# Two batches to a DRAM line and a double slot; one batch in eight stored by GpSimd as whole lines to an output of its own

## The chip, the core and the metric

The kernel runs on one core of one Trainium2 chip. The core has TensorE (matmuls, PE in the profile, with PEld for its weight loads), VectorE (DVE), ScalarE (ACT), GpSimd (POOL) and SyncE (SP), and 16 DMA engines that serve all its queues. The time is the device time of one execution in microseconds; of the kernel before there are three runs.

## What is computed

For each of 64 batches, x is 512 rows of 512 and the context is 77 rows of 512, both float32:

```python
scores = jnp.einsum('brd,bfd->brf', H_real, H_fake)
weights = jax.nn.softmax(scores, axis=-1)
context = jnp.einsum('brf,bfd->brd', weights, H_fake)
return H_real + context
```

H_real is x (64 x 512 x 512) and H_fake is ctx_1024 (64 x 77 x 512).

## The kernel before

The host lays x and the context out transposed. `xcT` has one block of 128 lines for each batch, a line for each SBUF partition: 308 floats of context (4 chunks x 77 keys) and 2048 of x (4 tiles x 4 chunks x 128 rows), 9424 bytes used of 9472. `outT` has 128 lines of 2048 floats (8192 bytes) for each batch. All 64 batches are worked in a row, in a pipeline three steps deep, with the order of the work on each engine written out by hand and semaphores between them. Slots are reused every `UNROLL` = 8 batches: eight `xc_sb` for inputs and eight `out_sb` for sums.

- **SyncE** loads a batch with one DMA (L178; batch 0 in two parts, L182). The first eight loads go at once. The load of batch n waits (`reload`, L194) until the four chunks of batch n - 8 have been added, since the add is the last reader of its slot. At the end SyncE stores the last two batches chunk by chunk (`store_by_chunk`, L189) and waits for all stores.
- **TensorE**, in step t, turns the context of batch t - 1 (L302), makes the scores of batch t (L292, 64 matmuls; waits for that batch's load, L283), turns the probabilities of t - 1 (L312) and attends for t - 2 (L325, two matmuls per chunk).
- **VectorE** takes the maximum, makes the low parts of the split operands, inverts the sums and adds x to the context of batch t - 2, four chunks (L420). The add of a slot's first chunk waits for the store that last read the slot (L416).
- **ScalarE** exponentiates, copies, and at the end of step t stores batch t - 2 with one DMA (L374), all but the batches n with n mod 8 = 3 (`BY_POOL`).
- **GpSimd** normalises, arranges the context, and three steps later (step t with t mod 8 = 6) stores that one batch in eight. It uses two DMAs, of 126 and of 2 lines, with each line cut into two pieces of 4096 bytes (`HALVES`); for batch 3 they have 120 and 6 lines, and ScalarE stores the other two.

Below, batch numbers count from 0; "the last pair" is batches 62 and 63.

Of the kernel before, what the change touches and what calls it, by code (L numbers as in the profile page):

```python
# [35 lines left out]
F32 = mybir.dt.float32  # L36
# [5 lines left out]
P = 128  # L42
UNROLL = 8
Q = 32
H = 64
DMA = 16
WARM = 8
KEYS = 77
TILES = 4
CHUNKS = 4  # L50
# [2 lines left out]
MANY = 126  # L53
MANY_FIRST = 120
HALVES = 2

class Batch:
# [11 lines left out]
def cross_attention(nc, xcT, outT):  # L70
    B, _, W = xcT.shape
    K, T, C = KEYS, TILES, CHUNKS
    R = T * P
    USED = C * K + T * R
    Z = K - Q
    assert USED <= W
    assert 2 * Q < K < 3 * Q and K + Z <= P and R == C * P
    assert UNROLL % 2 == 0 and C * R * 4 <= 4 * 2048

    PEEL = (B - 1) % UNROLL
# [3 lines left out]
    with ExitStack() as stack:  # L85
# [7 lines left out]
            return stack.enter_context(nc.semaphore(name))  # L93

        xc_sb = [sbuf(f"xc_sb{s}", [P, W]) for s in range(UNROLL)]
        x_sb = [slot[:, C * K:USED].rearrange("p (t c r) -> p t c r", t=T, c=C) for slot in xc_sb]
        ctxT_sb = [slot[:, 0:C * K].rearrange("p (c k) -> p c k", c=C) for slot in xc_sb]

        out_sb = [sbuf(f"out_sb{s}", [P, C * R]) for s in range(UNROLL)]  # L100
        identity = sbuf("identity", [P, P])
        ones = sbuf("ones", [P, 512], F32R)
        neg_max = [sbuf(f"neg_max{s}", [P, T]) for s in range(2)]
# [12 lines left out]
        ctx_ps = psum("ctx_ps", [P, 512])  # L116
        context = [psum(f"context{c}", [P, R]) for c in range(C)]

        x_loaded = [semaphore(f"x_loaded{s}") for s in range(UNROLL)]
        first_rest_loaded = semaphore("first_rest_loaded")  # L120
        stored = [semaphore(f"stored{s}") for s in range(UNROLL)]
# [21 lines left out]
        context_ready = semaphore("context_ready")  # L143
        chunk_added = semaphore("chunk_added")

        assert B % UNROLL == 0 and BY_POOL + 3 < PEEL and BY_POOL < UNROLL - 2

        def lists(b):
            cuts = (0, MANY_FIRST, MANY) if b.offset == BY_POOL else (0, MANY, P)  # L150
            return [slice(n, m) for n, m in zip(cuts, cuts[1:])]

        def stores_of(slot, rounds):
            return rounds * 2 if slot == BY_POOL else rounds

        HALF = C * K + T // 2 * R
# [15 lines left out]

        @block.sync
        def _(sp):
            def load(b):
                if b.offset > 0:
                    sp.dma_start(xc_sb[b.slot][:, 0:USED], xcT[b.index, :, 0:USED]).then_inc(x_loaded[b.slot], DMA)  # L178
                    return

                for part, loaded in ((slice(0, HALF), x_loaded[0]), (slice(HALF, USED), first_rest_loaded)):
                    sp.dma_start(xc_sb[0][:, part], xcT[0, :, part]).then_inc(loaded, DMA)  # L182

            def store_by_chunk(b):

                for c in range(C):
                    sp.wait_ge(chunk_added, b.index * C + c + 1)
                    part = slice(c * R, c * R + R)
                    sp.dma_start(outT[b.index, :, part], out_sb[b.slot][:, part]).then_inc(stored[b.slot], DMA)  # L189
# [7 lines left out]
            for t in range(UNROLL):  # L197
                load(Batch(0, t))

            rounds = B // UNROLL - 1  # L200
            with sp.Fori(0, rounds) as i:
                for u in range(UNROLL):
                    reload(i, UNROLL + u)
            for t in range(UNROLL + rounds * UNROLL, B):
                reload(0, t)

            for t in range(B - 2, B):
                store_by_chunk(Batch(0, t))

            for s in range(UNROLL):  # L210
                by_chunk = s in ((B - 2) % UNROLL, (B - 1) % UNROLL)
                stores = stores_of(s, len(range(s, B, UNROLL))) + (C - 1 if by_chunk else 0)
                sp.wait_ge(stored[s], stores * DMA)
            sp.wait_ge(rest_stored, DMA)

        @block.gpsimd
        def _(pool):
            nc.gpsimd.memset(identity[:], 0.0).then_inc(identity_zeroed, 1)

            pool.wait_ge(identity_zeroed, 1)  # L220
            nc.gpsimd.affine_select(out=identity[:], in_=identity[:], compare_op=ALU.not_equal, fill=1.0,
                                    base=0, pattern=[[-1, P]], channel_multiplier=1).then_inc(identity_ready, 1)

            def arrange_ctx(b):

                cols, source = ctx_cols[b.parity], ctxT_sb[b.slot]
                nc.gpsimd.tensor_copy(cols[:, :, 0:K], source[:])  # L227
                nc.gpsimd.tensor_copy(cols[:, :, K:K + Z], source[:, :, Q:K]).then_inc(ctx_cols_ready, 1)  # L228

            def wait_for_sums(b):  # L230
                if b.offset >= 2:

                    pool.wait_ge(probs_turned, b.index - 1)

                pool.wait_ge(inv_sum_ready, b.index + 1)

            def normalise(b):

                scale = inv_sum[b.parity][:].unsqueeze(2)
                for cols, keys in ((slice(0, K), slice(0, K)), (slice(K, K + Z), slice(Q, K))):  # L240
# [12 lines left out]
            def step(i, t):  # L253

                b = Batch(i, t + 1)
                pool.wait_ge(x_loaded[b.slot], b.round * DMA + DMA)
# [8 lines left out]
            pool.wait_ge(x_loaded[0], DMA)  # L265
            arrange_ctx(Batch(0, 0))
            steps(pool, step, end=B - 1)
            wait_for_sums(Batch(0, B - 1))
            normalise(Batch(0, B - 1))

        @block.tensor
        def _(pe):
# [7 lines left out]
            pe.wait_ge(pads_zeroed, 6)  # L280

            def score(b):
                pe.wait_ge(x_loaded[b.slot], b.round * DMA + DMA)  # L283
# [61 lines left out]
        def _(act):  # L345
# [43 lines left out]
            def step(i, t):  # L389
# [14 lines left out]
        def _(dve):  # L404
# [105 lines left out]
```

## Time and profile before

| | |
|---|---|
| Median of 3 runs | 353.05 us (352.33 to 353.42) |
| Profiled execution, device time | 353.92 us |
| Its span, first to last instruction | 352.1 us |
| TensorE | 96% busy, granted clock 0.997 |
| VectorE, ScalarE, GpSimd | 79%, 76%, 36% busy |
| Moved by DMA | 144.53 MB, 410 GB/s over the span |

The page divides the span into 40 slices and gives for each the busy share of every engine and the bytes moved. The chain of waits is followed back from the last instruction; a row of it has the start, the length and what it was. A DMA queue's row has its packets, its bytes and the share of 16 engines' time that its packets took. Here queue q1 is SyncE's, q10 ScalarE's and q0 GpSimd's. One packet is one contiguous piece, or a four-byte write to a semaphore.

### The profile page before, as it was taken

The numbers are of one execution on the slowest core, as the hardware profiler recorded it, in microseconds if no ns is written. First come the engines' busy times: TensorE is split into PE (matmuls) and PEld (weight loads), VectorE is DVE, ScalarE is ACT, GpSimd is POOL, SyncE is SP. The second block draws the span as 40 slices with busy tenths as digits, with TensorE's granted clock in tenths as the row PEclk, the third lists the DMA queues.
The fourth block names the chain that finished last, engine by engine and source line by source line (L and its number), as shares of the span: only waits on it lengthen the run. The fifth ranks groups of instructions, "written<-read, shape, count | busy, mean of one in ns | idle before, by whom it ended". The sixth has DMA issues, their size and how long they took to land.

```text
span 352.1 us, 13821 instructions
## 1 busy us (share of the span) xinstructions
PE 337.4 (96%) x5128; PEld 292.5 (83%) x5128; DVE 277.6 (79%) x519; ACT 268.2 (76%) x833; POOL 127.8 (36%) x278
## 2 busy tenths in 40 slices
PE   7899999999999999999998999999999999999983
PEld 5788888888888888888887888788888888888862
DVE  2488878788888888877987878878888778878785
ACT  2788778778778877877877778868778778768781
POOL 1442443245234344335424254244433245233240
PEclk9999999999999999999999999999999999999998
DMA  7999999999999999999999999999999999999778
GB/s 298 423 401 422 426 416 384 424 423 428 424 422 428 423 427 425 429 425 425 427 427 425 424 428 423 424 428 424 421 425 420 428 429 420 426 426 417 303 271 329
DMA packets 21092, 144.53 MB, mean 410 GB/s; under 512 B 2774, under 2 KB 2774, under 8 KB 6098
## 3 DMA queue, kind: packets, MB, share of 16 engines
q1 hardware_dynamic: 10512, 79.30, 54.0%
q10 hardware_dynamic: 7780, 56.64, 38.4%
q0 software_dynamic: 2784, 8.38, 6.1%
q8 instruction: 10, 0.16, 0.2%
q14 instruction: 6, 0.05, 0.0%
HBM read 77.20 MB, written 67.11 MB: 410 GB/s over the span
## 4 chain that ended last, share of the span: by engine, by line
PE 51%; DMA 38%; DVE 4%; issue 3%; ACT 2%; SPq 0%; DVEq 0%; ACTq 0%
DMA xc_sb<-xcT 38%; PE scores L292 25%; PE context L325 16%; PE pT_ps L312 6%; PE ctx_ps L302 4%; DVE out_sb L420 3%; ACT exps L385 1%; ACT pT L348 1%; DVE ctx L425 1%; DVE pT L425 0%; SPq L182 0%; DVEq L85 0%; ACTq L85 0%; DVE inv_sum L453 0%; SPq L178 0%
## 5 line engine op out<-in xcount | busy, mean ns | idle before, releaser
L420 DVE TENSOR_TENSOR out_sb<-context,xc_sb 128x512 f32<-128x512 f32 x256 | 164.3, 684 | 0.9
L348 ACT ACTIVATE pT<-pT_ps 96x512 fp32r<-96x512 f32 (+2 forms) x192 | 113.4, 591 | 66.8 <-PE pT_ps L312 64.5
L292 PEld LDWEIGHTS scores<-xc_sb 128*64 128x64 f32 x4096 | 142.3, 136 | 17.8 <-DMA xc_sb<-xcT 11.1
L292 PE MATMUL scores<-xc_sb 128*64 128x77 f32 x4096 | 152.3, 231 | 4.7 <-DMA xc_sb<-xcT 4.2
L242 POOL TENSOR_TENSOR probs<-exps,inv_sum 128x308 f32<-128x308 f32 (+1 forms) x128 | 73.7, 597 | 209.1 <-DVE inv_sum L453 115.3
L325 PE MATMUL context<-pT,ctx 128*128 128x512 f32 x512 | 133.4, 403 | 0.8 <-issue 0.8
L325 PEld LDWEIGHTS context<-pT,ctx 128*128 128x128 f32 x512 | 91.4, 189 | 17.4 <-issue 1.2
L385 ACT ACTIVATE exps<-scores,neg_max 128x77 f32<-128x77 f32 x256 | 78.3, 318 | 6.1 <-DVE neg_max L445 6.1
L445 DVE TENSOR_REDUCE neg_max<-scores 128x4 f32<-128x308 f32 x64 | 30.6, 479 | 60.4 <-PE scores L292 60.4
L348 ACT ACTIVATE ctx<-ctx_ps 128x512 fp32r<-128x512 f32 (+1 forms) x128 | 75.8, 592 | 2.3
L385 ACT ACTIVATION_READ_ACCUMULATOR exps<-scores,neg_max 128x1 f32 x256 | 51.3, 200 | 0.0
L425 DVE TENSOR_TENSOR pT<-pT_ps,pT 77x512 fp32r<-77x512 f32 x64 | 43.4, 677 | 1.1 <-ACT pT L348 1.0
L425 DVE TENSOR_TENSOR ctx<-ctx_ps,ctx 77x512 fp32r<-77x512 f32 x64 | 43.3, 677 | 0.7 <-ACT ctx L348 0.6
L312 PE MATMUL pT_ps<-identity,probs 128*128 128x128 f32 x256 | 41.9, 286 | 2.0 <-DVE pT L425 2.0
L302 PEld LDWEIGHTS ctx_ps<-identity,ctx_cols 128*128 128x128 f32 x256 | 31.5, 140 | 9.2 <-issue 0.9
L302 PE MATMUL ctx_ps<-identity,ctx_cols 128*128 128x128 f32 x256 | 38.4, 272 | 0.7 <-DVE ctx L425 0.7
L312 PEld LDWEIGHTS pT_ps<-identity,probs 128*128 128x128 f32 x256 | 26.7, 140 | 7.7 <-POOL probs L242 1.9
L227 POOL COPY ctx_cols<-xc_sb 128x308 f32<-128x308 f32 x64 | 28.5, 446 | 3.4 <-DMA xc_sb<-xcT 3.4
L228 POOL COPY ctx_cols<-xc_sb 128x180 f32<-128x180 f32 x64 | 21.6, 338 | 0.0
L453 DVE RECIPROCAL inv_sum<-row_sum 128x4 f32<-128x4 f32 x64 | 11.4, 178 | 6.4 <-ACT exps L385 2.7
L250 POOL DMA_DIRECT2D outT<-out_sb x16 | 11.2, 704 | 0.0
L276 PE MATMUL context<-ones 128*128 128x512 f32 x8 | 3.8, 648 | 1.6 <-DVE ones L406 1.6
(12 smaller groups left out, 6.4 us busy)
## 6 DMA issues: line engine op xcount, KB each, us to landing
xc_sb<-xcT SPq DMA_DIRECT2D x63, 1178.0 KB, 24.3
outT<-out_sb ACTq DMA_DIRECT2D x54, 1024.0 KB, 12.2
outT<-out_sb POOLq DMA_DIRECT2D x7, 1008.0 KB, 18.4
outT<-out_sb SPq DMA_DIRECT2D x8, 256.0 KB, 2.9
outT<-out_sb POOLq DMA_DIRECT2D x1, 960.0 KB, 18.5
xc_sb<-xcT SPq DMA_DIRECT2D x1, 666.0 KB, 4.0
xc_sb<-xcT SPq DMA_DIRECT2D x1, 512.0 KB, 4.9
outT<-out_sb POOLq DMA_DIRECT2D x7, 16.0 KB, 19.6
```

What stands on the lines that cost most here:

```text
L227: nc.gpsimd.tensor_copy(cols[:, :, 0:K], source[:])
L228: nc.gpsimd.tensor_copy(cols[:, :, K:K + Z], source[:, :, Q:K]).then_inc(ctx_cols_ready, 1)
L242: last = nc.gpsimd.tensor_tensor(probs[b.parity][:, :, cols], source, scale.to_broadcast(list(source.shape)), ALU.mult)
L292: last = nc.tensor.matmul(tiles(scores[b.parity])[h, t, :], x_sb[b.slot][:, t, c, h], ctxT_sb[b.slot][:, c, :], start=(c == 0), stop=(c == ...
L302: last = nc.tensor.transpose(ctx_ps[:, c * P:(c + 1) * P], ctx_cols[b.parity][:, c, :], identity[:])
L312: last = nc.tensor.transpose(pT_ps[:, t * P:(t + 1) * P], probs[b.parity][:, t, :], identity[:])
L325: last = nc.tensor.matmul(context[c][:], ctx[b.parity][n][:, c * P:(c + 1) * P], pT[b.parity][n][:], start=(n == 0), stop=(n == 1))
L348: return nc.scalar.activation(out, in_, ACT.Copy)
L385: last = nc.scalar.activation(exps[s][:, r, :], tiles(scores[s])[:, r, :], ACT.Exp, bias=neg_max[s][:, r:r + 1], accum_out=row_sum[s][:, r ...
L420: nc.vector.tensor_tensor(out, context[c][:].rearrange("p (t r) -> p t r", t=T), x_sb[b.slot][:, :, c, :], ALU.add).then_inc(chunk_added, 1)
L425: return nc.vector.tensor_tensor(out, value, high.bitcast(F32), ALU.subtract)
L445: nc.vector.tensor_reduce(neg_max[b.parity][:], tiles(scores[b.parity]), AX.X, ALU.max, negate=True).then_inc(neg_max_ready, 1)
```

## The change

`xcT` becomes 32 blocks of 128 lines: a line holds the context and x of two batches behind one another, 18848 bytes used of 18944. SBUF has four double slots `pair_sb` in place of eight single ones, and four `sums_sb` in place of eight `out_sb`. `outT` has lines of 16384 bytes, two batches each.

Batches 0 to 5 are still loaded one by one (`SINGLES` = 6), from and to halves of the double lines; from batch 6 on one DMA loads two. It waits until the second batch of the pair that held the slot has been added. ScalarE stores pairs, one DMA at the end of every odd step, except in the pair that holds a `BY_POOL` batch, where it stores the first batch alone. GpSimd stores batches 11, 19, ... 59 into another output, `outP`, of 14 groups of nine lines with a gap of one line between groups: 126 lines as whole lines of 8192 bytes, and the last two lines, in halves, into the gaps of two groups. Batch 3 goes to `outT` as 120, 6 and 2 lines, as before. VectorE's wait for a free slot of sums comes at the first batch of a pair alone, for the pair's store and for GpSimd's.

```diff
-        xc_sb = [sbuf(f"xc_sb{s}", [P, W]) for s in range(UNROLL)]
-        out_sb = [sbuf(f"out_sb{s}", [P, C * R]) for s in range(UNROLL)]
+        pair_sb = [sbuf(f"pair_sb{s}", [P, W]) for s in range(UNROLL // 2)]
+        ONE = USED // 2
+        BOTH = [slice(n * ONE, n * ONE + ONE) for n in range(2)]
+        X = [slice(n * N, n * N + N) for n in range(2)]
+        sums_sb = [sbuf(f"sums_sb{s}", [P, 2 * N]) for s in range(UNROLL // 2)]
+        out_sb = [sums_sb[s // 2][:, X[s % 2]] for s in range(UNROLL)]
...
+        def wait_for_load(engine, b):
+            if b.offset == 0:
+                engine.wait_ge(first_loaded, DMA)
+            elif b.offset < SINGLES:
+                engine.wait_ge(single_loaded[b.offset], DMA)
+            elif b.offset >= SINGLES:
+                rounds = b.round if b.slot < SINGLES else b.round + 1
+                engine.wait_ge(pair_loaded[b.slot // 2], rounds * DMA)
...
+            def load_singles():
+                for part, loaded in ((slice(0, HALF), first_loaded), (slice(HALF, ONE), first_rest_loaded)):
+                    sp.dma_start(pair_sb[0][:, part], xcT[0, :, part]).then_inc(loaded, DMA)
+                for n in range(1, SINGLES):
+                    part = BOTH[n % 2]
+                    sp.dma_start(pair_sb[n // 2][:, part], xcT[n // 2, :, part]).then_inc(single_loaded[n], DMA)
             def load(b):
-                    sp.dma_start(xc_sb[b.slot][:, 0:USED], xcT[b.index, :, 0:USED]).then_inc(x_loaded[b.slot], DMA)
+                slot = b.slot // 2
+                sp.dma_start(pair_sb[slot][:, 0:USED], xcT[b.pair, :, 0:USED]).then_inc(pair_loaded[slot], DMA)
             def reload(i, t):
-                sp.wait_ge(chunk_added, (b.index - UNROLL) * C + C)
+                sp.wait_ge(chunk_added, (b.index + 1 - UNROLL) * C + C)
                 load(b)
...
             def store(b):          # GpSimd
                 pool.wait_ge(chunk_added, b.index * C + C)
-                for lines in lists(b):
-                    nc.gpsimd.dma_start(outT[b.index, lines], out_sb[b.slot][lines],
-                                        max_dma_last_dim=C * R * 4 // HALVES).then_inc(stored[b.slot], DMA)
+                sums = sums_sb[b.slot // 2]
+                if b.offset == BY_POOL:
+                    for lines in lists():
+                        nc.gpsimd.dma_start(outT[b.pair, lines, X[1]], sums[lines, X[1]],
+                                            max_dma_last_dim=N * 4 // HALVES).then_inc(pool_stored, DMA)
+                    return
+                nc.gpsimd.dma_start(outP[b.round, :, 0:MANY // GROUPS], sums[0:MANY, X[1]]).then_inc(pool_stored, DMA)
+                nc.gpsimd.dma_start(outP[b.round, 0:P - MANY, MANY // GROUPS], sums[MANY:P, X[1]],
+                                    max_dma_last_dim=N * 4 // HALVES).then_inc(pool_stored, DMA)
...
             def store(b):          # ScalarE
                 act.wait_ge(chunk_added, b.index * C + C)
-                lines = slice(MANY if b.offset == BY_POOL else 0, P)
-                act.dma_start(outT[b.index, lines], out_sb[b.slot][lines]).then_inc(
-                    rest_stored if b.offset == BY_POOL else stored[b.slot], DMA)
+                cols = X[0] if b.slot == BY_POOL else slice(0, 2 * N)
+                act.dma_start(outT[b.pair, :, cols], sums_sb[b.slot // 2][:, cols]).then_inc(
+                    pair_stored[b.slot // 2], DMA)
+                if b.offset == BY_POOL:
+                    rest = slice(MANY, P)
+                    act.dma_start(outT[b.pair, rest, X[1]], sums_sb[b.slot // 2][rest, X[1]]).then_inc(rest_stored, DMA)
...
-                if t >= 2 and (t == BY_POOL + 2 or t % UNROLL != BY_POOL + 2):
+                if t >= 3 and t % 2:
                     store(Batch(i, t - 2))
...
             def add(b, c):
                 dve.wait_ge(context_ready, b.index * C + c + 1)
-                if b.offset >= UNROLL and c == 0:
-                    dve.wait_ge(stored[b.slot], stores_of(b.slot, b.round) * DMA)
-                    if b.offset == BY_POOL + UNROLL:
+                if b.offset >= UNROLL and c == 0 and b.slot % 2 == 0:
+                    dve.wait_ge(pair_stored[b.slot // 2], b.round * DMA)
+                    if b.slot // 2 == BY_POOL // 2:
+                        dve.wait_ge(pool_stored, b.round * 2 * DMA)
+                    if b.offset == BY_POOL - 1 + UNROLL:
                         dve.wait_ge(rest_stored, DMA)
```

The last pair is still stored chunk by chunk by SyncE, into the two halves of its double lines.

## Rows read from the trace of the kernel before

**Rows 1.** The page: TensorE, DMA engines and bytes in 40 slices.
```profile
PE   7899999999999999999998999999999999999983
DMA  7999999999999999999999999999999999999778
GB/s 298 423 401 422 426 416 384 424 423 428 424 422 428 423 427 425 429 425 425 427 427 425 424 428 423 424 428 424 421 425 420 428 429 420 426 426 417 303 271 329
```

**Rows 2.** The chain of waits: start us, us, what (single rows of 300 pieces).
```profile
1.81 7.34 DMA xc_sb<-xcT
...
24.18 2.31 PE scores L292 x64
...
117.17 2.31 PE scores L292 x64
...
123.51 25.03 DMA xc_sb<-xcT
...
186.14 2.38 PE scores L292 x64
...
228.69 2.38 PE scores L292 x64
...
313.80 2.38 PE scores L292 x64
...
319.09 2.38 PE scores L292 x64
324.36 2.37 PE scores L292 x64
...
329.63 2.38 PE scores L292 x64
...
334.90 2.38 PE scores L292 x64
```

**Rows 3.** DMA queues, 110 to 128 us: packets, MB, share of 16 engines.
```profile
q1 hardware_dynamic: 527, 4.43, 58.3%
q10 hardware_dynamic: 447, 3.24, 42.8%
```

**Rows 4.** DMA queues, 343 to 349 us, stores by chunk in 2048-byte pieces.
```profile
q1 hardware_dynamic: 777, 1.43, 63.6%
```

**Rows 5.** The page, DMA issues: how many, KB each, us from issue to landing.
```profile
xc_sb<-xcT SPq DMA_DIRECT2D x63, 1178.0 KB, 24.3
outT<-out_sb ACTq DMA_DIRECT2D x54, 1024.0 KB, 12.2
outT<-out_sb POOLq DMA_DIRECT2D x7, 1008.0 KB, 18.4
outT<-out_sb SPq DMA_DIRECT2D x8, 256.0 KB, 2.9
...
outT<-out_sb POOLq DMA_DIRECT2D x7, 16.0 KB, 19.6
```

**Rows 6.** Line L178 from 305 us on, the last load: issue, then landing.
```profile
L178 SPq DMA_DIRECT2D xc_sb<-xcT x1: 333/333/333, 309.1 to 309.1; - x1
...
DMA to landing us min/median/max: 25.8/25.8/25.8
```

**Rows 7.** Line L374, ScalarE's stores issued between 100 and 330 us.
```profile
L374 ACTq DMA_DIRECT2D outT<-out_sb x38: 338/365/366, 102.8 to 325.5; - x38
```

**Rows 8.** Timeline of VectorE near the start: the later adds of batches 0, 1.
```profile
18.68 1.26 DVE L420 TENSOR_TENSOR out_sb<-context,xc_sb 128x512 f32<-128x512 f32 x2
...
23.88 1.26 DVE L420 TENSOR_TENSOR out_sb<-context,xc_sb 128x512 f32<-128x512 f32 x2
```

**Rows 9.** Timeline of the end: adds and store issues, all engines.
```profile
333.10 1.29 DVE L420 TENSOR_TENSOR out_sb<-context,xc_sb 128x512 f32<-128x512 f32 x2
...
336.02 0.34 ACTq L374 DMA_DIRECT2D outT<-out_sb  x1
...
336.77 1.39 POOL L250 DMA_DIRECT2D outT<-out_sb  x2
...
341.12 0.35 ACTq L374 DMA_DIRECT2D outT<-out_sb  x1
...
343.68 5.36 SPq L189 DMA_DIRECT2D outT<-out_sb  x8
```

**Rows 10.** Stages of the end: busy us (count) by engine, clock, DMA share, GB/s.
```profile
334.00:336.00 2.00, 1.97 (x38) 1.60 (x39) 1.92 (x5) 1.94 (x7) 1.00 (x2) 1.00 0.09 33
...
350.00:352.10 2.10, 0.00 (x0) 0.00 (x0) 0.00 (x0) 0.00 (x0) 0.00 (x0) 0.50 0.36 136
```

More of the change, by code:

```diff
@@ L55 @@
 HALVES = 2
+GROUPS = 14
+SINGLES = 6
 class Batch:
@@ L67, in __init__, with cross_attention @@
         self.offset = offset
-def cross_attention(nc, xcT, outT):
-    B, _, W = xcT.shape
+        self.pair = i * (UNROLL // 2) + offset // 2
+def cross_attention(nc, xcT, outT, outP):
+    B, W = 2 * xcT.shape[0], xcT.shape[2]
     K, T, C = KEYS, TILES, CHUNKS
     R = T * P
-    USED = C * K + T * R
+    N = T * R
+    USED = 2 * (N + C * K)
     Z = K - Q
-    assert USED <= W
     assert 2 * Q < K < 3 * Q and K + Z <= P and R == C * P
-    assert UNROLL % 2 == 0 and C * R * 4 <= 4 * 2048
+    assert UNROLL == 8 and USED <= W and C * R * 4 <= 4 * 2048
     PEEL = (B - 1) % UNROLL
@@ L117, in cross_attention @@
         context = [psum(f"context{c}", [P, R]) for c in range(C)]
-        x_loaded = [semaphore(f"x_loaded{s}") for s in range(UNROLL)]
+        pair_loaded = [semaphore(f"pair_loaded{s}") for s in range(UNROLL // 2)]
+        first_loaded = semaphore("first_loaded")
         first_rest_loaded = semaphore("first_rest_loaded")
-        stored = [semaphore(f"stored{s}") for s in range(UNROLL)]
+        single_loaded = [None] + [semaphore(f"single_loaded{b}") for b in range(1, SINGLES)]
+        pair_stored = [semaphore(f"pair_stored{s}") for s in range(UNROLL // 2)]
+        pool_stored = semaphore("pool_stored")
         rest_stored = semaphore("rest_stored")
@@ L144, in cross_attention, with lists @@
         chunk_added = semaphore("chunk_added")
-        assert B % UNROLL == 0 and BY_POOL + 3 < PEEL and BY_POOL < UNROLL - 2
-        def lists(b):
-            cuts = (0, MANY_FIRST, MANY) if b.offset == BY_POOL else (0, MANY, P)
+        def wait_for_load(engine, b):
[6 more added lines that the diff above has]
+                engine.wait_ge(pair_loaded[b.slot // 2], rounds * DMA)
+        assert B % UNROLL == 0 and BY_POOL % 2 and BY_POOL + 3 < PEEL and BY_POOL < UNROLL - 2
+        def lists():
+            cuts = (0, MANY_FIRST, MANY)
             return [slice(n, m) for n, m in zip(cuts, cuts[1:])]
-        def stores_of(slot, rounds):
-            return rounds * 2 if slot == BY_POOL else rounds
         HALF = C * K + T // 2 * R
@@ L175, in _ @@
         def _(sp):
-            def load(b):
-                if b.offset > 0:
-                    sp.dma_start(xc_sb[b.slot][:, 0:USED], xcT[b.index, :, 0:USED]).then_inc(x_loaded[b.slot], DMA)
[L179 to L189, printed above, removed]
+            def load_singles():
[4 more added lines that the diff above has]
+                    sp.dma_start(pair_sb[n // 2][:, part], xcT[n // 2, :, part]).then_inc(single_loaded[n], DMA)
+            def load(b):
+                slot = b.slot // 2
+                sp.dma_start(pair_sb[slot][:, 0:USED], xcT[b.pair, :, 0:USED]).then_inc(pair_loaded[slot], DMA)
             def reload(i, t):
                 b = Batch(i, t)
-                sp.wait_ge(chunk_added, (b.index - UNROLL) * C + C)
+                sp.wait_ge(chunk_added, (b.index + 1 - UNROLL) * C + C)
                 load(b)
-            for t in range(UNROLL):
+            load_singles()
+            for t in range(SINGLES, UNROLL, 2):
                 load(Batch(0, t))
@@ L201, in _ @@
             with sp.Fori(0, rounds) as i:
-                for u in range(UNROLL):
+                for u in range(0, UNROLL, 2):
                     reload(i, UNROLL + u)
-            for t in range(UNROLL + rounds * UNROLL, B):
+            for t in range(UNROLL + rounds * UNROLL, B, 2):
                 reload(0, t)
             for t in range(B - 2, B):
[L208 to L213, printed above, removed]
+                b = Batch(0, t)
+                for c in range(C):
+                    part = slice(t % 2 * N + c * R, t % 2 * N + c * R + R)
+                    sp.wait_ge(chunk_added, b.index * C + c + 1)
+                    sp.dma_start(outT[b.pair, :, part], sums_sb[b.slot // 2][:, part]).then_inc(
+                        pair_stored[b.slot // 2], DMA)
+            sp.wait_ge(pool_stored, len(range(BY_POOL, B, UNROLL)) * 2 * DMA)
             sp.wait_ge(rest_stored, DMA)
+            for s in range(UNROLL // 2):
+                last = s == (B - 1) % UNROLL // 2
+                sp.wait_ge(pair_stored[s], (len(range(2 * s, B, UNROLL)) + (2 * C - 1 if last else 0)) * DMA)
         @block.gpsimd
@@ L248, in store @@
                 pool.wait_ge(chunk_added, b.index * C + C)
[L249 to L251 removed]
+                sums = sums_sb[b.slot // 2]
[7 more added lines that the diff above has]
+                                    max_dma_last_dim=N * 4 // HALVES).then_inc(pool_stored, DMA)
             def step(i, t):
                 b = Batch(i, t + 1)
[L256 removed]
+                wait_for_load(pool, b)
                 if t >= 1:
@@ L263, in step @@
                     store(Batch(i, t - 3))
-            pool.wait_ge(x_loaded[0], DMA)
+            wait_for_load(pool, Batch(0, 0))
             arrange_ctx(Batch(0, 0))
@@ L282, in score @@
             def score(b):
-                pe.wait_ge(x_loaded[b.slot], b.round * DMA + DMA)
+                wait_for_load(pe, b)
                 if b.offset >= 2:
@@ L495 @@
     ctxT = np.asarray(ctx_1024).reshape(B, K, C, P).transpose(0, 3, 2, 1).reshape(B, P, C * K)
-    assert K == KEYS and T == TILES and C == CHUNKS
-    W = -(-(R * C + C * K) // LINE) * LINE
-    xcT = np.zeros((B, P, W), np.float32)
-    xcT[:, :, 0:C * K] = ctxT
-    xcT[:, :, C * K:C * K + R * C] = xT
+    assert K == KEYS and T == TILES and C == CHUNKS and B % 2 == 0
+    N = R * C
+    W = -(-2 * (N + C * K) // LINE) * LINE
+    xcT = np.zeros((B // 2, P, W), np.float32)
+    both = xcT[:, :, 0:2 * (N + C * K)].reshape(B // 2, P, 2, N + C * K)
+    both[:, :, :, 0:C * K] = ctxT.reshape(B // 2, 2, P, C * K).transpose(0, 2, 1, 3)
+    both[:, :, :, C * K:] = xT.reshape(B // 2, 2, P, N).transpose(0, 2, 1, 3)
+    for n in range(2):
+        one = slice(n * (N + C * K), (n + 1) * (N + C * K))
+        xcT[:, :, one] = both[:, :, n]
     nc = bacc.Bacc("TRN2", target_bir_lowering=False, num_devices=1)
     xcT_dram = nc.dram_tensor("xcT", xcT.shape, F32, kind="ExternalInput").ap()
-    outT_dram = nc.dram_tensor("outT", (B, P, C * R), F32, kind="ExternalOutput").ap()
-    cross_attention(nc, xcT_dram, outT_dram)
+    outT_dram = nc.dram_tensor("outT", (B // 2, P, 2 * N), F32, kind="ExternalOutput").ap()
+    outP_dram = nc.dram_tensor("outP", (B // UNROLL, GROUPS, MANY // GROUPS + 1, N), F32, kind="ExternalOutput").ap()
+    cross_attention(nc, xcT_dram, outT_dram, outP_dram)
     result = run_bass_kernel_spmd(nc, [{"xcT": xcT}], core_ids=[0])
-    outT = result.results[0]["outT"]
-    return np.ascontiguousarray(outT.reshape(B, P, C, T, P).transpose(0, 3, 4, 2, 1)).reshape(B, R, D)
+    outT, outP = result.results[0]["outT"], result.results[0]["outP"][1:]
+    mine = outT[(BY_POOL + UNROLL) // 2::UNROLL // 2, :, N:2 * N]
+    mine[:, 0:MANY] = outP[:, :, 0:MANY // GROUPS].reshape(-1, MANY, N)
+    mine[:, MANY:P] = outP[:, 0:P - MANY, MANY // GROUPS]
+    return np.ascontiguousarray(outT.reshape(B // 2, P, 2, C, T, P).transpose(0, 2, 4, 5, 3, 1)).reshape(B, R, D)
```

6 lines of the change are left out of this document (4 added, 2 removed).

## The prediction

> **What bounds the kernel now.** I read the 40 slices first. TensorE is nine tenths busy nearly everywhere, and so are the DMA engines, at about 425 GB/s [rows 1]; two candidates, so the busy shares decide nothing. The chain of waits does. From 24.18 to 117.17 us it runs through TensorE alone, 18 batches at 5.166 us, or 41.33 us for eight [rows 2]. From 123.51 us it contains loads, and the scores of batches eight apart then start at 186.14 and 228.69 us, 42.55 us apart; 85.11 us later two more rounds are done [rows 2]. So TensorE sets the pace for a third of the time, eating up a lead in loaded batches, and the DMA sets it after that. At TensorE's own pace batch 63 would have started its scores at 24.18 + 59 x 5.166 = 329.0 us. It started at 334.90: the DMA costs 5.9 us, and all that the change can win there is this. The last load agrees: issued at 309.1, landed 25.8 us later, at 334.9 [rows 6].
>
> **What a packet costs.** Rows 3 and 4 have the same two unknowns, a ns per packet and b us per MB, with 18 x 16 = 288 and 6 x 16 = 96 us of engine time. SyncE's queue: 527a + 4.43b = 0.583 x 288 = 167.9 us [rows 3]; 777a + 1.43b = 0.636 x 96 = 61.1 us [rows 4]. That gives a = 11.3 ns and b = 36.6 us per MB. But the two shares of the first window add to 101.1% [rows 3]: packets overlap by 3.2 us over 974, 3.3 ns each, which leaves 8 ns. In the DMA-bound stretch a batch takes 5.27 to 5.29 us [rows 2]; one engine's 8 packets of 9424 and 8 of 8192 bytes and two semaphore writes need 5.15 us for the bytes, which leaves 7 ns each. I take 7, between 0 (long lines bring nothing) and 11.3.
>
> *Long lines.* On a busier engine a round loses 4 x 9 packets of loads (eight lines and a semaphore write), 3 x 9 of ScalarE's stores and 9 of GpSimd's: 72 x 7 ns = 0.50 us. 42.05 us is still above TensorE's 41.33, so the DMA stays the bound. Until the last load it is 29 x 9 + 22 x 9 + 6 x 9 = 513 packets, **3.6 us** (0 to 5.8). That engine would deliver the last load at 331.3 us.
>
> *A store that moves.* ScalarE stored batch 58 at 325.5 us [rows 7], ahead of the last load's end. In a pair with a GpSimd batch it is now issued when batch 59 has been added, a step later and behind that load. 8 x 8192 bytes an engine are **2.5 us** less before the last load (0 to 2.5). The pair 56, 57 is being stored while the last pair is loaded, packet for packet; perhaps 1 us of it is left. I take 0.4 of that: 331.3 - 2.5 - 0.4 = 328.4 us.
>
> *A pair lands whole.* This is what is paid. Batch 62 began at 329.63, five us before batch 63's load was in [rows 2]. Now both come at 328.4, batch 62 starts then, and batch 63 follows at TensorE's pace: 328.4 + 5.17 = **333.6 us**, where it was 334.9. Of 6.5 us won in the queue, 1.3 are left.
>
> *Later issue.* A load waits for the second batch of a pair; it is issued 16.0 us after that batch's scores began (batch 1: 9.15 to 25.14 [rows 2, 8]) and needed 7 x 5.17 - 16 = 20.2 us later at TensorE's pace, where it was 25.3. Alone, 8 turns of one load and one store packet take 10.4 us and the fixed part 2 us (a 256 KB store lands in 2.9 with 0.7 of data [rows 5]), 15.2 with GpSimd's nine packets between. There is room, and a queue with 5 us or more in it. At the start, though, batch 7 would be in at 9.15 + 6 x 2.82 = 26.1 us, and the next load, and the first store too, wait for the add that ends at 25.14 instead of 19.94 [rows 2, 8]. Engines may idle up to 1 us; the ones that lag don't. I add nothing, and keep 1 us for the range.
>
> *Waits.* VectorE's wait for GpSimd's store comes one batch earlier, with its adds, the reciprocal and through them TensorE's attend behind it. Counted from the scores of its batch, GpSimd's store is issued at 23.0 (batch 59: 313.80 to 336.77) and lands by 42.6 (19.6 later); it is needed at 7 x 5.17 + 14.0 = 50.2, since a first add comes 14.0 us after its batch's scores (batch 60: 319.09 to 333.10) [rows 2, 5, 9]. Its nine long packets take the turns that 18 short ones took in half the turn. Nothing; the cover is 7.6 us. ScalarE issues half the DMAs, 0.37 us each [rows 7], off the path. GpSimd still issues two, behind nothing that is late. The single loads are cut as before: nothing.
>
> *The end.* Before, 17.2 us passed from batch 63's scores to the end, S + 17.2. Counted from S: ScalarE issued batch 60 at +1.1 and 61 at +6.2, GpSimd 59 at +1.9, SyncE the eight chunks from +8.8 to +14 [rows 9]. The DMA stopped at 350 + 0.36 x 2.1 = 350.8, S + 15.9 [rows 10]. Now batch 60 goes with 61 at +6.2. The engines, which had run down to a share of 0.09 at 334 to 336 us [rows 10], have only GpSimd's store until then. From about +7.5 they have 16 KB lines, 8 x 0.61 = 4.8 us, and 64 chunk lines of 2048 bytes at 82 ns with their semaphore writes, 5.3 us: done at S + 17.6. A chunk line also waits for a 16 KB packet at each turn. So the tail grows by **1.7 us** (0 if VectorE's last add still decides, 2.5 if GpSimd's store is in the way too), to S + 18.9.
>
> **Sum.** 333.6 + 18.9 = 352.5 us of span, against 352.1. The median of the runs lies 0.95 us above that span (353.05), so 353.4 us: 0.1% slower, that is no change.
>
> **What a page says of long transfers.** The rows above show engines with queued work at all times, so a transfer's fixed 2 us is hidden. The Trainium skill, "DMA: Bandwidth & Descriptors", section "Anatomy of one DMA", fits a single DMA with 2.0 us plus its bytes at 436 GB/s. By that, 52 fewer large DMAs would be worth up to 104 us; it would end in the first rival below. The trace doesn't agree: the queues hold work throughout [rows 1, 3].
>
> **Rivals.**
>
> *DMA no longer binds* (0.08). For it: only 1.2 us a round are between the two paces. Against: 7 ns a packet gives 0.5. Then batch 62 starts at 323.9, 63 at 329.0, and the end is 348.0, or 348.9 us in the median.
>
> *GpSimd's whole lines spread over all 16 engines, eight each* (0.12). For it: nothing in the trace fixes the split of a form it doesn't hold. The busier engines lose 0.3 us in each of six rounds, 1.9 in all: 351.5 us. The same page, section "Why a DMA increments its semaphore by 16 and not by 1", takes the number of engines as the largest up to 16 that divides both slowest dimensions, 14 for 126 and 14, and names an exception with 16 engines for some GpSimd copies. The 42.55 us round goes with nine lines.
>
> *Queues run dry* (0.2, slower). Pairs bring work in lumps of 10.4 us at TensorE's 10.33. If at the first lump the DMA has emptied its queue, that time is lost up to the last load, because after it DMA work always exceeds TensorE's. It decides if the first reload's packets start after the eighth load's end, 26.1 us. At 25.2 + 2 they start at 27.2: 1.1 us, and a second lump as long again before the queue builds up: 2 us, 355.4 us.
>
> *Long lines don't do what they say* (0.07): lines are cut into old sizes. All of 3.6 us is missing: 357.0 us.
>
> *The forecast* (0.53): single terms off by half a us.
>
> **Numbers.** 80% lie between 350.6 and 355.5: the bottom takes in the 16-engine split and 11 ns a packet, the top the dry queues. A measurement can tell about 0.3%, 1.06 us, so same is 352.0 to 354.1. Of the forecast's 0.53, 0.38 lie there. Faster 0.33: the two fast rivals, and 0.13 of the forecast, where the tail doesn't grow. Slower 0.29: the two slow rivals, and 0.02 of the forecast.
>
> **What would show it.** Rounds of 42.0 us between DMA-bound scores; the last pair landing near 328.4 and batch 63's scores at 333.6; a DMA share of 1.0 from 26 us to 328; a low one around S + 1 to S + 4; last chunk stores that land later than 3 us. Wrong if batch 62's scores start before 326 or after 331, if the share dips near 26 us, if GpSimd's queue moves its 126 lines in other shares, or if the end follows batch 63's scores by 17.2 us.

## The result, and the profile after

The changed kernel takes 352.52 us in the median of 19 runs (351.46 to 353.93), the kernel before 353.32 us in 19. The ratio, estimated from all runs and so not quite the quotient of the two medians, is 0.9971 with a 95% interval of 0.9960 to 0.9983: **0.3% faster**. A second set gave 0.9967 (0.9951 to 0.9983). The time lies inside the range that was given (350.6 to 355.5), but the forecast was 0.1% slower, and that side is wrong. The profiled execution took 351.91 us, with a span of 350.2. So the two profiled spans differ by 1.9 us where the medians differ by 0.8 to 0.9; a second profile of the changed kernel has 350.8. Part of this is the profile before: its execution took 353.92 us, 0.6 above its kernel's median. Differences of half a us between single profiles mean nothing. Executions have a second, slower state, and one kernel below, "stores single", was in it in four of its seven runs and in its profile (365.1 us, clock 0.979), so its ratio is that of the three others (356.3 to 357.6 us) and its spans are left out.

From the page of the changed kernel, the 40 slices, the queues and the DMA issues (beside [rows 1, 5]):

```profile
DMA  7999999999999999999999999999999999999878
GB/s 300 421 383 407 405 370 420 423 430 425 432 421 434 425 429 430 431 420 437 420 434 425 438 424 423 431 434 423 428 433 427 423 440 417 434 421 438 349 285 315
...
q1 hardware_dynamic: 6336, 79.30, 53.7%
q10 hardware_dynamic: 4468, 56.64, 38.3%
q0 software_dynamic: 1776, 8.37, 6.1%
...
pair_sb<-xcT SPq DMA_DIRECT2D x29, 2356.0 KB, 18.8
outT<-sums_sb ACTq DMA_DIRECT2D x23, 2048.0 KB, 19.0
...
outP<-sums_sb POOLq DMA_DIRECT2D x7, 1008.0 KB, 17.0
```

From 61 to 324 us the slices now hold 417 to 440 GB/s, where they held 417 to 429, and from 18 to 53 us 370 to 407, where they held 401 to 426. ScalarE's stores of one batch take 18.3 us to land where they took 12.2 [rows 5], those of a pair 19.0. The chain of waits:

```profile
24.45 2.31 PE scores L321 x64
...
211.62 19.62 DMA pair_sb<-xcT
231.28 2.38 PE scores L321 x64
...
273.45 2.38 PE scores L321 x64
...
305.92 20.10 DMA pair_sb<-xcT
326.06 2.38 PE scores L321 x64
...
331.31 2.31 PE scores L321 x64
```

TensorE now sets the pace until 211 us (until 170 in the second profile), not 123 [rows 2]. In the DMA-bound part a round of eight batches takes 273.45 - 231.28 = 42.17 us, where it took 42.55. The last pair starts at 326.06, and batch 63 5.2 us later, at 331.2 in the list of its matmuls (the chain's row leaves out its first 0.07 us), where it was at 334.9 [rows 2]. Then the end: 350.2 is 19.0 us after batch 63's scores, before it was 17.2. So 3.7 us were won up to batch 63 and 1.8 given back behind it. The end's stages in the changed kernel (busy us and count by engine, clock, DMA share, GB/s), and the issues of its stores:

```profile
324.00:326.00 2.00, 2.00 (x11) 1.44 (x10) 1.92 (x5) 1.98 (x10) 0.00 (x0) 1.00 0.91 386
...
332.00:334.00 2.00, 2.00 (x53) 1.91 (x49) 1.23 (x3) 1.28 (x3) 2.00 (x5) 1.00 0.09 37
...
348.00:350.20 2.20, 0.00 (x0) 0.00 (x0) 0.00 (x0) 0.00 (x0) 0.00 (x0) 0.50 0.36 138
```

```profile
337.46 0.35 ACTq L403 DMA_DIRECT2D outT<-sums_sb  x1
...
340.02 6.98 SPq L228 DMA_DIRECT2D outT<-sums_sb  x8
```

The DMA engines run down to 0.09 just before GpSimd's last store, then work to 348.8. SyncE's eight issues spread over 6.98 us instead of 5.36 [rows 9].

### The profile page after: what moved, and what is told of

It is laid out like the page before. It is cut to its first block, busy times and chain, and to the rows that moved or that the text cites. A ratio compares the mean times of both kernels' runs of the same rounds, so it can differ in the third digit from the quotient of the medians.

```text
span 350.2 us, 13607 instructions
## 1 busy us (share of the span) xinstructions
PE 336.1 (96%) x5128; PEld 292.5 (84%) x5128; DVE 277.4 (79%) x519; ACT 268.2 (77%) x833; POOL 126.6 (36%) x278
## 3 DMA queue, kind: packets, MB, share of 16 engines
HBM read 77.20 MB, written 67.11 MB: 412 GB/s over the span
## 4 chain that ended last, share of the span: by engine, by line
PE 72%; DMA 19%; ACT 3%; DVE 3%; issue 1%; SPq 0%; ACTq 0%; DVEq 0%
PE scores L321 33%; PE context L354 24%; DMA pair_sb<-xcT 19%; PE pT_ps L341 9%; PE ctx_ps L331 6%; ACT exps L417 2%; DVE sums_sb L454 2%; ACT pT L377 1%; DVE pT L459 1%; SPq L197 0%; ACTq L88 0%; DVEq L88 0%; DVE inv_sum L487 0%; SPq L204 0%; ACTq L414 0%
## 5 line engine op out<-in xcount | busy, mean ns | idle before, releaser
L454 DVE TENSOR_TENSOR sums_sb<-context,pair_sb 128x512 f32<-128x512 f32 x256 | 164.3, 684 | 1.3
L321 PE MATMUL scores<-pair_sb 128*64 128x77 f32 x4096 | 152.3, 231 | 2.3 <-DMA pair_sb<-xcT 1.9
L321 PEld LDWEIGHTS scores<-pair_sb 128*64 128x64 f32 x4096 | 142.3, 136 | 14.4 <-issue 9.6
L248 POOL COPY ctx_cols<-pair_sb 128x308 f32<-128x308 f32 x64 | 28.5, 445 | 3.8 <-DMA pair_sb<-xcT 3.8
L249 POOL COPY ctx_cols<-pair_sb 128x180 f32<-128x180 f32 x64 | 21.6, 338 | 0.0
L278 POOL DMA_DIRECT2D outP<-sums_sb x7 | 4.6, 657 | 0.0
## 6 DMA issues: line engine op xcount, KB each, us to landing
outT<-sums_sb ACTq DMA_DIRECT2D x8, 1024.0 KB, 18.3
```

## The experiments

Batch numbers count from 0. "S" is the start of batch 63's scores in the list of TensorE's matmuls, "E" that of batch 62's; a row of the chain of waits can begin up to 0.1 us later. The ratios are to the kernel before in runs on the same chip, with their 95% intervals.

| kernel | ratio | interval | E | S | span | end after S |
|---|---|---|---|---|---|---|
| changed kernel | 0.9971 | 0.9960 to 0.9983 | 326.1 | 331.2 | 350.2 | 19.0 |
| changed kernel, second set | 0.9967 | 0.9951 to 0.9983 | 326.7 | 331.9 | 350.8 | 19.0 |
| stores of 60, 61 single | 0.9886 | 0.9869 to 0.9904 | 327.4 | 332.6 | 349.4 | 16.8 |
| the same, second set | 0.9927 | 0.9902 to 0.9952 | 327.1 | 332.3 | 349.1 | 16.9 |
| store of 58 a step earlier | 0.9964 | 0.9948 to 0.9980 | 326.8 | 332.0 | 351.0 | 19.0 |
| short lines | 1.0092 | 1.0073 to 1.0110 | 330.1 | 335.2 | 354.4 | 19.2 |
| loads single | 1.0030 | 1.0017 to 1.0043 | 328.4 | 333.6 | 352.6 | 19.0 |
| loads single, short store lines | 0.9997 | 0.9985 to 1.0009 | 327.4 | 332.7 | 351.9 | 19.2 |
| stores single | 1.0088 | 1.0059 to 1.0116 | | | | |
| stores of 0, 1, 60, 61 single | 0.9917 | 0.9898 to 0.9935 | 326.3 | 331.5 | 348.4 | 16.9 |
| GpSimd's stores in halves | 1.0300 | 1.0282 to 1.0319 | 339.6 | 344.7 | 363.7 | 19.0 |
| last pair's loads single | 0.9927 | 0.9904 to 0.9950 | 326.6 | 331.7 | 349.4 | 17.7 |

### What a long line is worth

DRAM is laid out with the two batches of a pair as separate blocks; each DMA, wait and order stays.

```diff
-                sp.dma_start(pair_sb[slot][:, 0:USED], xcT[b.pair, :, 0:USED]).then_inc(pair_loaded[slot], DMA)
+                sp.dma_start(pair_sb[slot][:, 0:USED].rearrange("p (n w) -> p n w", n=2),
+                             xcT[b.pair, :, :, 0:ONE].rearrange("n p w -> p n w")).then_inc(pair_loaded[slot], DMA)
...
+                    to = outT[b.pair].rearrange("n p w -> p n w")
+                    source = sums_sb[b.slot // 2][:].rearrange("p (n w) -> p n w", n=2)
```

> The changed kernel with every DMA, wait and order as it is, but with DRAM laid out so that each of its long lines is two lines (9424-byte loads, 8192-byte stores). Packet theory (7 ns for each of some 510 packets an engine until the last load): 3.6 us later: batch 62's scores at 329.7, span 353.8, ratio 1.001. Rival (it is the issue in pairs and the order of turns that counts, long lines bring next to nothing): 326 to 327, span 350.5, ratio 0.997 as the changed kernel.

Batch 62's scores came at 330.08 and the span is 354.4: 4.0 us later than in the changed kernel, 3.4 than in its second profile. In the medians it is 356.31 against 352.5, 3.8 us, and by the two ratios 1.2%, 4.3 us. All of the gain hangs on long lines: the rest of the change with short lines is **slower than before, by 0.9%**. What one packet costs does not follow as simply as the expectation had it. Loads and ScalarE's stores together got 29 x 8 + 22 x 8 = 408 packets more on an engine before the last load, not 513, since merged DMAs still save their semaphore writes and GpSimd keeps its whole lines. At 7 ns these are 2.9 us. And ScalarE's queue had stored more when batch 62 began (to 330.1 us):

```profile
q10 hardware_dynamic: 6943, 53.15, 38.3%
```

That is 0.85 and 0.52 MB more than in the changed kernel's two profiles (52.30 and 52.63, below), 1.9 and 1.2 us at 36.6 / 16 us per MB. It leaves 2.1 to 2.2 us for the packets, 5 ns each.

### The end

```diff
+                if t >= B - 2:
+                    store_half(Batch(0, t - 2))
-                if t >= 3 and t % 2:
+                elif t >= 3 and t % 2:
                     store(Batch(i, t - 2))
```

`store_half` stores one batch of a pair when it has been added. (ScalarE's last loop round is written out for it.)

> The changed kernel with batches 60 and 61 stored one by one by ScalarE (steps 62 and 63) in place of one pair at step 63. If the 1.7 us by which the end grew (19.0 us from batch 63's scores to the end of the span, before 17.2) come from that pair waiting for batch 61, this gives them back: 17.3 us after batch 63's scores, span 348.5, ratio to the kernel before 0.992. Rival: the end is set by GpSimd's store of batch 59 or by short chunk packets behind long ones of any store; then 18.5 to 19 us stay, span 350, ratio 0.996 to 0.997.

> The changed kernel with batches 60 and 61 stored one by one, once more, beside the changed kernel on the same chip. End 16.9 us after batch 63's scores against 19.0: 2 us under the changed kernel in the median, ratio to the kernel before 0.989 to 0.992.

The end comes 16.8 and 16.9 us after S, against 19.0 in both profiles of the changed kernel. The spans are 0.8 to 1.7 us shorter, as E came later in both (327.4, 327.1), before the edit can act. The second set ran on the same chip as the second of the changed kernel: 350.91 against 352.48 us in the median, 1.6 us. The cost of the pair that waits for batch 61 is shown, and this kernel beats the changed one and the one before. Its issues in the second set:

```profile
333.34 0.34 ACTq L413 DMA_DIRECT2D outT<-sums_sb  x1
...
338.50 0.34 ACTq L413 DMA_DIRECT2D outT<-sums_sb  x1
```

Batch 60's store goes out at S + 1.1, into the stretch that was idle.

### A store moved ahead of the last load

```diff
+                if t == B - 4:
+                    store_half(Batch(0, t - 2))
+                elif t != B - 3 and t >= 3 and t % 2:
                     store(Batch(i, t - 2))
```

> The changed kernel with batch 58 stored at the end of step 60, when it has been added, as before, and not with step 61. Sum theory (my prediction's term): a store of 1 MB that comes ahead of the last load costs it 2.5 us, so the last pair lands and batch 62's scores start at 328.5 in place of 326.06, span 352.7. Rival (turns): while both queues hold work each load packet is passed by one store packet, whichever store it belongs to, so the last pair lands at 326 to 326.5 and the span stays at 350.2; only the store backlog grows.

E is 326.8 (the changed kernel's second profile: 326.7), the median 352.25 us. A megabyte more was queued ahead of the last load's end, and the load wasn't later: it took 20.1 us to land in both. The rival holds: whose store it is doesn't matter. The queues of the DMA engines say why; from the span's start to E, packets, MB and share, first the kernel before (to 334.9, when its last load had landed), then the changed kernel (to 326.1; of its second profile, to 326.7, the store queue alone), then this one (to 326.8):

```profile
q1 hardware_dynamic: 9360, 77.21, 55.1%
q10 hardware_dynamic: 7490, 54.54, 38.8%
```

```profile
q1 hardware_dynamic: 5184, 77.20, 56.0%
q10 hardware_dynamic: 4092, 52.30, 37.9%
```

```profile
q10 hardware_dynamic: 4112, 52.63, 38.1%
```

```profile
q1 hardware_dynamic: 5184, 77.20, 55.9%
q10 hardware_dynamic: 4104, 52.43, 38.1%
```

All loads are in (77.20 MB) in each. ScalarE's queue had stored 2.24 MB less in the changed kernel (1.91 in the second profile), and 2.11 MB less with batch 58's store issued early: it only stood in the queue.

### Who passes whom: the size of load and store packets

Here every load is one batch, issued when its own half is free; stores stay in pairs.

```diff
-                slot = b.slot // 2
-                sp.dma_start(pair_sb[slot][:, 0:USED], xcT[b.pair, :, 0:USED]).then_inc(pair_loaded[slot], DMA)
+                part = BOTH[b.slot % 2]
+                sp.dma_start(pair_sb[b.slot // 2][:, part], xcT[b.pair, :, part]).then_inc(x_loaded[b.slot], DMA)
...
-                sp.wait_ge(chunk_added, (b.index + 1 - UNROLL) * C + C)
+                sp.wait_ge(chunk_added, (b.index - UNROLL) * C + C)
```

> The changed kernel with every load one batch (9424-byte packets, half of a double slot, issued when that half's batch has been added); stores stay in pairs. If the pair's landing whole is what is paid, batch 62 no longer waits for 63's load: its scores start at TensorE's pace (324.2) and 63's at 329.2 to 330, end 19.0 us later, span 348.5, ratio 0.991, though 2 us of packet time are given back. The DMA share from 24 to 26 us, 0.61 in the changed kernel, is back near 1. Rival: the long load packets carried the gain; the last load lands at 331 or later and the span is 350.5 or more.

My expectation failed: batch 62 starts at 328.4 and 63 at 333.6, not at 324.2 and 329.2. With 19.0 us behind it the median is 0.3% above the kernel before. The second kernel adds short store lines.

> As the kernel with single loads and paired stores, but the stores in 8192-byte lines, so that a turn is one load packet of 9424 bytes and one store packet of 8192, as before and as in the changed kernel (there both are doubled). If single loads lost because each 9424-byte load packet was passed by a 16384-byte store packet, the loads get ahead again: ScalarE's stores take 15 us or more to land in place of 12.3 (2048 KB each), batch 63's scores start at 332 or earlier in place of 333.6 although 1.4 us of packets are given back. If they lost by the packets alone it gets worse still: 335 and span 354.

It has more packets, and yet it is 1.1 us faster in the median (353.39 against 354.47, sets on different occasions; the ratios' intervals don't meet). The landing of loads and of stores, first with long store lines, then with short:

```profile
pair_sb<-xcT SPq DMA_DIRECT2D x63, 1178.0 KB, 22.8
outT<-sums_sb ACTq DMA_DIRECT2D x23, 2048.0 KB, 12.3
```

```profile
pair_sb<-xcT SPq DMA_DIRECT2D x63, 1178.0 KB, 21.4
outT<-sums_sb ACTq DMA_DIRECT2D x23, 2048.0 KB, 15.2
```

> The changed kernel with all stores of ScalarE one batch each, 8192-byte packets, issued when the batch has been added; loads stay in pairs. Backlog theory: stores in pairs are what let the loads get ahead at the end (2.3 MB fewer are stored when the last load is in). With single ones that is gone, and 1.4 us of packets too: batch 62's scores start at 331 to 333, 63's at 336 to 338, end 17.3 us later, span 354 to 355.5, slower than the kernel before. Rival (packets are what counts): only 1.4 us are lost, batch 62's scores at 327.5, and with the shorter end the span is 350.

```diff
+                if t >= 2 and (t - 2) % UNROLL != BY_POOL:
+                    store_half(Batch(i, t - 2))
```

The direction is as expected, 0.9% slower. The profile points to another reason than the expected one, to late stores and not to late loads: VectorE waits for a slot of sums, which it does in neither profile of the changed kernel. But that execution took 365.1 us, and how much such waits cost in the three runs near 357 us, which the ratio rests on, isn't shown.

```profile
DVE sums_sb L466 <- DMA outT<-sums_sb: 14.5, 3, 9.2
```

Its stores took 22.8 us in the median and up to 42.5.

### GpSimd's whole lines

```diff
-                if b.offset == BY_POOL:
-                    for lines in lists():
+                if True:
+                    for lines in lists(b):
```

> The changed kernel with GpSimd's stores as before: 126 and 2 lines of the first output in 4096-byte halves (the second output stays unwritten and is not read). Packets alone: 6 x 9 x 7 ns = 0.4 us, and the span stays within half a us of 350.2. Rival (turns): each short packet waits for a long load and a long store packet, so 18 turns of 1.46 us take 26 us in place of 17, the store lands later than VectorE's next first add into that slot needs it (27 us after its issue), and VectorE waits for it in each round: 1 to 4 us a round where it decides, span 354 or more.

The rival, and more than it said: 364.04 us, 3.0% slower than before. (The edit also sends these stores back to `outT`; the two differences weren't separated.) VectorE's wait for stores, and the landing of the second of GpSimd's two DMAs, by which both are in, as they count on one semaphore:

```profile
DVE sums_sb L454 <- DMA outT<-sums_sb: 16.2, 4, 4.7
...
outT<-sums_sb POOLq DMA_DIRECT2D x7, 16.0 KB, 30.4
```

In the changed kernel it lands in 20.8 us:

```profile
outP<-sums_sb POOLq DMA_DIRECT2D x7, 16.0 KB, 20.8
```

Needed it is 27.2 us after the issue (50.2 - 23.0 in the prediction's count). With whole lines the cover is 6.4 us, with halves it is gone. Once long lines are in the other two queues, GpSimd's whole lines are worth 11.5 us, not the 0.4 us of its packets.

### The gap near the start

From 24 to 28 us, first the changed kernel, then the one that stores batches 0, 1, 60 and 61 singly:

```profile
24.00:28.00 4.00, 4.00 (x77) 3.61 (x75) 3.15 (x7) 3.01 (x7) 1.82 (x4) 1.00 0.82 264
```

```profile
24.00:28.00 4.00, 4.00 (x76) 3.58 (x74) 3.19 (x7) 3.02 (x8) 1.81 (x4) 1.00 0.99 374
```

```diff
-                if t >= B - 2:
+                if t in (2, 3) or t >= B - 2:
                     store_half(Batch(i, t - 2))
```

> The changed kernel with batches 60 and 61 stored one by one, and batches 0 and 1 too (ScalarE, steps 2 and 3), so that the DMA engines have the first store at 20 us and don't run dry between 24 and 28 us, where the changed kernel moved 264 GB/s. If that gap costs its 1.6 us up to the last load: 424 GB/s or so from 24 to 28, batch 62's scores at 324.5 to 325, span 347.3, ratio 0.984 to 0.985. Rival: the early gap is only store work put off, the last pair lands where it did in the kernel with the single stores at the end; ratio 0.9886 again.

The engines do run dry in the changed kernel, as the prediction feared: a share of 0.82 over 4 us leaves 0.7 us idle, and 264 GB/s against 424 is 1.5 us of work by bytes. Filled, E is 326.3, where the profiles of kernels without the filling have 326.1 and 326.7 (changed kernel), 326.8 (batch 58 early) and 327.4 and 327.1 (with the end alone). The ratio is 0.9917 against 0.9886 and 0.9927 with the end alone. A gain of 2 us isn't there; one of the gap's own 0.7 us would be hidden in this spread.

### Does the last pair wait for its second half?

The last two batches are loaded singly, and batches 56 to 61 (without 59) stored singly in short lines, to keep the turns even.

```diff
+            for t in range(B - 2, B):
+                part = BOTH[t % 2]
+                sp.wait_ge(chunk_added, (t + 1 - UNROLL) * C)
+                sp.dma_start(pair_sb[t % UNROLL // 2][:, part], xcT[t // 2, :, part]).then_inc(last_loaded[t % 2], DMA)
```

> The changed kernel with the last two batches loaded one by one (each when its own slot half is free), and batches 56 to 61, save GpSimd's, stored one by one in 8192-byte lines from step 58 on, so that load and store packets stay matched. If the pair's landing whole costs batch 62 its wait (with short lines everywhere, single loads brought batch 63's scores forward from 335.2 to 332.7), batch 62's scores start at 324.3 and 63's at 329.3 to 330.5, where TensorE's own pace sets them; end 16.9 us later, span 346.5 to 347.4, ratio 0.982. Rival: short load packets at the very end let the stores in, as in the kernel with single loads: batch 63's load lands after 331 and the ratio stays at 0.989.

Neither: S is 331.7, no better than the 331.2 and 331.9 of the changed kernel, and the end is the earlier one of single stores, a little longer (17.7).

```profile
295.19 20.97 DMA pair_sb<-xcT
316.20 2.38 PE scores L328 x64
321.47 2.31 PE scores L328 x64
326.64 2.31 PE scores L328 x64
331.80 2.31 PE scores L328 x64
```

From 316.20 TensorE runs at its own pace. The wait had moved to batch 60, a pair earlier, and no change to the last pair's loads can win it back. The changed kernel has it there too: its batches 60 and 62 start at 315.61 and 326.06, 10.45 us apart, where two batches at TensorE's pace take 10.33. The second profile of the changed kernel ran on the same chip:

> The changed kernel itself once more, for a second profile beside the others. Its first profile had batch 62's scores at 326.06 and a span of 350.2, which is 0.6 us under the median of its runs. If the first profile is typical, 326 to 327 and a span of 350 to 351, 19.0 us after batch 63's scores; if my sum was right and the first profile lucky, 328 or later and 352 or more.

It has 326.69 and 350.8. The sum was wrong, not the first profile.

## Why the prediction was wrong on the side, point by point

- **The bound** was read rightly: TensorE's pace first, then the DMA's. The first load in the chain of waits comes at 123 us before and at 211 and 170 us in the two profiles after; with short lines it comes at 139 us.
- **Long lines, 3.6 us**: right in kind, and perhaps a little too large. The load queue's packets took 0.551 x 334.9 = 184.5 us of each engine up to E before and 0.560 x 326.1 = 182.6 us after, with the same bytes and 29 x 9 = 261 packets fewer: 7 ns each. Putting 408 of the 513 packets back cost 3.4 to 4.0 us in profiles and 3.8 in medians, but 1.2 to 1.9 us of that went with more stored bytes, which leaves 5 ns each. The round was given as 42.05 us and is 42.17. GpSimd's groups of nine lines leave the round above the 41.7 us that eight lines an engine would have given; that rival is not borne out.
- **A store that moves, and what is left of the pair 56, 57: this step failed.** It took 2.5 + 0.4 = 2.9 us of store work from ahead of the last load, by asking which stores are issued before it. Issuing batch 58's store early changed nothing. What counts is how much has been stored when the last load is in: 54.54 MB before, 52.30 after. 2.24 MB at 36.6 / 16 us per MB are 5.1 us, 2.2 more than the 2.9; the second profile's 1.91 MB are 4.4 us. In the prediction's own terms it is what is left of the pair 56, 57 that was mis-sized. ScalarE had issued 51 batches by E, 53.48 MB, and stored 52.30; the 1.2 MB left are 2.7 us, where 1 us was guessed and 0.4 taken. (Batch 58's 1.05 MB are the other 2.4.) A store of one batch stands in the queue for 18.3 us instead of 12.2, and the work is done later, in the stretch that had been idle. That the pairing and later issue of the stores is what leaves more of them behind fits these rows, but no run shows it: the kernel with single stores was to show it, and its profile is of the 365.1 us execution. E came at 326.1 and 326.7 instead of 328.4: that is the whole miss of the span, 352.5 against 350.2 and 350.8. In the medians only 0.9 us were missed, 353.4 against 352.5.
- The sum was made on the slowest engine alone, and with the measured 2.24 MB it would give 334.9 - 3.6 - 5.1 = 326.2. That this meets the first profile's 326.1 is partly luck: the second has 326.7, the packets may be worth 1 us less (513 at 5 ns are 2.6), and the gap near the start, 0.7 to 1.5 us, is left out. The last two would put E later, so something of their size must stand on the other side. Before, the shares in the last stages ahead of the last landing were low:

```profile
330.00:332.00 2.00, 2.00 (x61) 1.91 (x58) 1.17 (x2) 1.55 (x3) 1.55 (x4) 1.00 0.76 319
332.00:334.00 2.00, 2.00 (x12) 1.75 (x12) 1.95 (x4) 1.37 (x7) 0.00 (x0) 1.00 0.34 142
```

  With shares of 0.76 and 0.34, 0.48 + 1.32 us of the engines' mean time stood idle there, while a load was still out, against 0.2 us at 324 to 326 in the changed kernel. I read this as a few engines still loading when most had finished, and as engines that now finish closer together. Neither this nor its cause is shown by any run, and the terms are not separated.
- **A pair lands whole.** With short lines, single loads started batch 62 at 327.4 and pairs at 330.1: 2.6 us. Single loads are also issued earlier, so this doesn't show that the whole landing is what costs. In the changed kernel the price at the end, the 5 us by which batch 62 was said to wait for 63's load, isn't there: TensorE's stall had moved to batch 60, and single loads for the last pair won nothing. The order of the numbers (S is one batch after E) was right, its use as a cost was too simple.
- **Later issue and the dry queue.** The dip came where it was said, at 24 to 28 us, and was filled without a gain that could be measured. The rival's 2 us didn't come. Whether the 0.7 us that the engines idled are lost up to the last load, as it argued, these runs can't tell.
- **The waits.** VectorE never waited for GpSimd's store; the cover of 7.6 us is 6.4 by the measured landing. The prediction named the turns, but said of the whole lines only that they cost nothing; without them 11.5 us are lost.
- **The end, S + 18.9**: 19.0 in both profiles. Its cause, batch 60's store held back, is shown by the kernels that undo it, which gave 2.1 us back behind S in the profiles and 1.6 in medians of the same chip.
- The Trainium skill, "DMA: Bandwidth & Descriptors", section "Queues, rings and completion order", says that each DMA engine takes the queues in turn and drains a packet before it switches. The runs agree: stores of 2048 KB landed in 12.3 us in 16384-byte packets and in 15.2 us in 8192-byte ones, beside the same loads. The page puts typically 9 to 17 descriptors in a packet. A packet of the profile's rows is one line or piece, and an estimate with turns of one piece gives 26 us for GpSimd's halves (18 turns of 1.46 us), where 30.4 us were measured; no row shows the turns themselves.
- **Fewer DMAs.** The 104 us that the prediction worked out from the fixed 2.0 us of the Trainium skill, "DMA: Bandwidth & Descriptors", section "Anatomy of one DMA", which is fitted on GpSimd's path, didn't come: the medians differ by 0.8 us.
- **The other rivals.** The DMA still binds late in the kernel, so TensorE's 348.9 us isn't reached. That long lines bring nothing is refuted by the short-line kernel: without them the time is 356.3 us.

In numbers: the last load is in 8.2 to 8.8 us earlier, where 3.6 + 2.9 us were forecast. Batch 63 starts 5.2 us after it, which leaves 3.0 to 3.7 us against before, and the end takes 1.8 us of them.

## What to carry to other kernels

When DMA queues are never empty, don't ask which transfer is issued ahead of which; ask what share of the turns each queue gets, by its packet length, and how much of the work that nobody waits for can be left until the end. Lengthen the lines of all queues together: a queue that keeps short packets beside long ones falls behind, and whoever waits for it stalls. And when transfers are merged, keep them apart at the end of the kernel, where a lump that waits for its second half leaves the engines idle.

## What the runs showed of the hardware

- A packet of 8 to 19 KB costs some 5 to 7 ns beyond its bytes when the queues are full: 1.9 us of packet time for 261 packets an engine in the load queue, 2.1 to 2.2 us for 408 in the kernel with short lines.
- Three queues share the engines, and the one with short packets falls behind. GpSimd's 4096-byte packets beside 18848- and 16384-byte ones took 30.4 us for what 8192-byte ones did in 20.8.
- A store of 1 MB issued ahead of a load, on a queue with a backlog, didn't delay the load (326.8 against 326.7 us, one profile each).
